# Places 1 to 4 of the first product in halves of two tiles

### Which function is being tuned?

```python
def layernorm(x): return (x - mean(x)) / sqrt(var(x) + 1e-5)       # over the last axis

# x: 4096 x 128, adj: 4096 x 4096, W: 128 x 128, W1: 128 x 16, W2: 16 x 128 x 128, b: 16 x 128, all float32
h = maximum(layernorm(x), 0)
d = sum(adj, axis=1) ** -0.5
x = x + ((adj * d[:, None] * d[None, :]) @ h) @ W.T                # first product with adj
h = maximum(layernorm(x), 0)
node = h @ W1
mixed = einsum('nk,nkf->nf', node, einsum('nc,kcf->nkf', h, W2))
x = x + maximum(adj @ mixed + node @ b, 0)                         # second product with adj
```

### What was edited?

Places 1 to 4 come in two halves. The panel's units are stored a second time in the input `adj_h`, with the columns of tiles 0 and 1 ahead of those of tiles 2 and 3, so that a half is one transfer of 4 KB a partition. For each half the queue issues half the panel, then two far tiles, then two strips. VectorE makes the column sum, the degrees and the strip additions of a half before it turns to the other; ScalarE sums two far tiles, takes the roots and makes two features. TensorE asks for a place's first two row sums near the end of the place before, and for the last two in the middle of step 1 of the place; in the first two steps of a place it leaves out the one chunk that belongs to the place's own group, and makes up for both after the second step, when the second half of the panel has landed. The split of strip 7 (`SPLIT`) is dropped, and the small low parts of w1 and b move from before the first column sum to place 4. The bytes loaded and the products computed stay the same. Cut are access patterns of the split units.

```diff
@@ -59,6 +59,9 @@
 AGAIN = (6, 3)
 
 
+HALVED = (1, 2, 3, 4)
+
+
...
@@ -95,9 +98,9 @@
     LOW = slice(ROOM, 2 * ROOM)
     B_LOW = slice(2 * ROOM, 3 * ROOM)
     SPARE = 5
-
-
-    SPLIT = [G - 1, 2 * G - 1]
+    HC, HG = CH // 2, G // 2
+
+    SPLIT = [G - 1]
     assert F == P and NC == 8 and NU == 8 and G == UJ
 
...
@@ -296,6 +299,10 @@
 
             return adj_u[u * NC * P:(u + 1) * NC * P, :][bass.ds(c * P, P), :]
 
+        def half_source(u, c, h):
+
+            return adj_h[u * NC * P:(u + 1) * NC * P, :][bass.ds(c * P, P), h * UJ * HC:(h + 1) * UJ * HC]
+
         def tile(buf, t):
             return buf[:, t * P:(t + 1) * P]
 
...
@@ -335,9 +342,32 @@
             return max([j + 1 for j in range(k) if strip_base(j) < a + n and a < strip_base(j) + strip_size(j)],
+
+            return buf.rearrange("p (h j i) -> p j h i", h=2, j=n)
+
+        def halves_out(c):
+            return total[c][:, :].rearrange("p (h i) -> p h i", h=2)
+
+        def sums_of(q):
+
+            return (0, 1) if q in HALVED else (None,)
+
+        def sums_until(q, h):
...
@@ -430,10 +475,14 @@
                     a, b_ = (group_at(q) * G + t) * P, (q + kept(q)) * CH
                     sp.dma_start(far_of(q, t), adj[a:a + P, b_:b_ + far_width(q)]).then_inc(s_far[t], 16)
 
-            def load_panel(q):
+            def load_panel(q, h=None):
                 for i, p in enumerate(panel_places(q)):
-                    sp.dma_start(slots[:, UNIT_SLOT[p, q], :],
-                                 unit_source(group_at(p), group_at(q))).then_inc(s_panel[q % 2][i], 16)
+                    slot = slots[:, UNIT_SLOT[p, q], :]
+                    if h is None:
+                        sp.dma_start(slot, unit_source(group_at(p), group_at(q))).then_inc(s_panel[q % 2][0][i], 16)
+                    else:
+                        sp.dma_start(slot[:, h * UJ * HC:(h + 1) * UJ * HC],
+                                     half_source(group_at(p), group_at(q), h)).then_inc(s_panel[q % 2][h][i], 16)
 
             def load_last_rows():
                 for q in range(1, NM - E):
...
@@ -464,32 +513,43 @@
                     load_x(1)
 
 
-            load_panel(1)
-            load_far(1, 0, 2)
+            load_panel(1, 0)
+            load_far(1, 0, HG)
             load_rest_of_first()
-            load_far(1, 2, G)
-            load_strips(G, 2 * G - 1)
+            load_strips(G, G + HG)
+            load_panel(1, 1)
+            load_far(1, HG, G)
+            load_strips(G + HG, 2 * G)
             sp.wait_ge(s_natsum, G)
-            load_panel(2)
-            load_strip(2 * G - 1)
+            load_panel(2, 0)
             sp.wait_ge(s_natsum, 2 * G)
-            load_far(2)
-            load_strips(2 * G, 3 * G)
+            load_far(2, 0, HG)
+            load_strips(2 * G, 2 * G + HG)
+            load_panel(2, 1)
+            load_far(2, HG, G)
+            load_strips(2 * G + HG, 3 * G)
             sp.wait_ge(s_natsum, 3 * G)
-            load_panel(3)
+            load_panel(3, 0)
             sp.wait_ge(s_step, 2 * G)
-            load_far(3)
-            load_strips(3 * G, 4 * G)
+            load_far(3, 0, HG)
+            load_strips(3 * G, 3 * G + HG)
+            load_panel(3, 1)
+            load_far(3, HG, G)
+            load_strips(3 * G + HG, 4 * G)
 
             sp.wait_ge(s_natsum, 4 * G)
-            for q in range(4, NC):
+            sp.wait_ge(s_step, 3 * G)
+            load_panel(4, 0)
+            load_strips(4 * G, 4 * G + HG)
+            load_panel(4, 1)
+            load_x(2)
+            load_strips(4 * G + HG, 5 * G)
+            for q in range(5, NC):
                 if q < NM:
                     sp.wait_ge(s_step, (q - 1) * G)
                 else:
                     sp.wait_ge(s_half, halves_of(q - 2)[1])
                 load_panel(q)
-                if q == 4:
-                    load_x(2)
                 if q == AGAIN[0] - 1:
                     sp.dma_start(slots[:, UNIT_SLOT[AGAIN], :],
...
@@ -597,10 +657,10 @@
             for dst in [w1_hi[:, r:r + K] for r in STACK] + [w1_both[:, 0:K]]:
                 nc.scalar.activation(dst, w1_raw[:, :], ACT.Copy).then_inc(s_w1, 1)
             nc.scalar.activation(b_three[:, :], b_raw[:, :], ACT.Copy).then_inc(s_b, 1)
-            def roots(q):
-                act.wait_ge(s_rows, q)
-                nc.scalar.activation(root[:, q * G:(q + 1) * G], rows[:, q * G:(q + 1) * G], ACT.Sqrt,
-                                     bias=zero[:, 0:1]).then_inc(s_root, 1)
+            def roots(q, h):
+                act.wait_ge(s_rows, sums_until(q, h))
+                mine = slice(q * G + tiles_of(h)[0], q * G + tiles_of(h)[-1] + 1)
+                nc.scalar.activation(root[:, mine], rows[:, mine], ACT.Sqrt, bias=zero[:, 0:1]).then_inc(s_root, 1)
 
             def features_high(q):
...
-                        act.wait_ge(s_far[t], 16 * q)
-                        nc.scalar.activation(far_of(q, t), far_of(q, t), ACT.Copy,
-                                             accum_out=natsum[:, q, t:t + 1]).then_inc(s_natsum, 1)
-                roots(q)
+                for h in sums_of(q):
+                    if q in FAR_SLOT:
+                        for t in tiles_of(h):
+                            act.wait_ge(s_far[t], 16 * q)
+                            nc.scalar.activation(far_of(q, t), far_of(q, t), ACT.Copy,
+                                                 accum_out=natsum[:, q, t:t + 1]).then_inc(s_natsum, 1)
+                    roots(q, h)
+                    if q in HALVED:
+                        act.wait_ge(s_coef, G + sums_until(q, h))
+                        for t in tiles_of(h):
+                            features(q * G + t, q % 2)
                 if q == NM:
 
                     first, end = halves_of(q - 1)
...
                 if q == 4:
                     std_x(2)
                 if q not in CUT:
                     continue
                 features_high(q)
+                if q == AGAIN[0]:
+                    act.wait_ge(s_again, 16)
                 first, end = halves_of(q)
                 if q == NM - 2:
 
...
@@ -882,41 +950,52 @@
                 nc.vector.tensor_tensor(dst, dst, strip_ahead(k)[:, CH:(NM - p) * CH],
                                         ALU.add).then_inc(s_strip_added, 1)
 
-            def column_sum(q):
-
-                first = True
-                for i, p in enumerate(panel_places(q)):
-                    held = slots[:, UNIT_SLOT[p, q], :]
-                    dve.wait_ge(s_panel[q % 2][i], panel_landed(q, i))
-                    low, high = held[:, 0:2 * CH], held[:, 2 * CH:4 * CH]
-                    if first:
-                        then(nc.vector.tensor_tensor(near[:, :], low, high, ALU.add), v)
-                    else:
-                        then(nc.vector.tensor_tensor(near[:, :], near[:, :], low, ALU.add), v)
-                        then(nc.vector.tensor_tensor(near[:, :], near[:, :], high, ALU.add), v)
-                    first = False
-                then(nc.vector.tensor_tensor(near[:, 0:CH], near[:, 0:CH], near[:, CH:2 * CH], ALU.add), v)
-                if q == 2:
-                    add_piece(1)
-                dve.wait_ge(s_strip_added, q * G - (q * G - 1 in SPLIT))
-                nc.vector.tensor_tensor(col_sum[:, :], near[:, 0:CH], part[:, (q - 1) * CH:q * CH],
+            def column_sum(q, h):
+
+                if h is None:
+                    n, mine = CH, slice(0, CH)
+                else:
+                    n, mine = HC, slice(h * HC, (h + 1) * HC)
+                size = UJ * n
+                held = [slots[:, UNIT_SLOT[p, q], (h or 0) * size:((h or 0) + 1) * size] for p in panel_places(q)]
+                for i, part_of in enumerate(held):
+                    dve.wait_ge(s_panel[q % 2][h or 0][i], panel_landed(q, i, h))
+                    if h is None:
+                        low, high = part_of[:, 0:2 * n], part_of[:, 2 * n:4 * n]
+                        if i == 0:
+                            then(nc.vector.tensor_tensor(near[:, :], low, high, ALU.add), v)
+                        else:
+                            then(nc.vector.tensor_tensor(near[:, :], near[:, :], low, ALU.add), v)
+                            then(nc.vector.tensor_tensor(near[:, :], near[:, :], high, ALU.add), v)
+                    elif i == 1:
+                        then(nc.vector.tensor_tensor(near[:, :], held[0], part_of, ALU.add), v)
+                    elif i > 1:
+                        then(nc.vector.tensor_tensor(near[:, :], near[:, :], part_of, ALU.add), v)
+                if h is not None:
+                    then(nc.vector.tensor_tensor(near[:, 0:CH], near[:, 0:CH], near[:, CH:2 * CH], ALU.add), v)
+                then(nc.vector.tensor_tensor(near[:, 0:n], near[:, 0:n], near[:, n:2 * n], ALU.add), v)
+                dve.wait_ge(s_strip_added, q * G - (q == 1 and h == 0))
+                first = (q - 1) * CH + mine.start
```

(178 more changed lines are left out.)

### Where does the old version spend its time?

The page is one execution under the profiler, slowest core; times in us unless marked ns, Lnnn a source line. Parts: engine busy times, 40 slices in busy tenths (PEclk is TensorE's granted clock), DMA queues, the critical chain, the costliest instruction groups (busy, mean ns, idle before and its releaser), DMA issues.

```text
span 575.8 us, 6510 instructions
## 1 busy us (share of the span) xinstructions
PE 523.4 (91%) x1992; PEld 353.9 (61%) x1992; DVE 448.2 (78%) x788; ACT 306.2 (53%) x518; POOL 100.5 (17%) x116
## 2 busy tenths in 40 slices
PE   0742996999999999999999999898999999999997
PEld 0320443444444666776777778675788888887785
DVE  2567786878879667957788989887888888888885
ACT  3344304040104528556576778785666767667663
POOL 0000000000000000024556656888000000000000
PEclk9977799999999999999999999999999999999999
DMA  8999999999777875500000000018899999999931
GB/s 331 430 418 421 378 424 417 418 423 417 305 291 275 313 288 220 220 0 2 0 2 1 1 1 2 1 46 300 314 373 374 378 376 387 368 377 387 393 129 29
DMA packets 25804, 147.25 MB, mean 256 GB/s; under 512 B 2688, under 2 KB 6960, under 8 KB 11568
## 3 DMA queue, kind: packets, MB, share of 16 engines
q1 hardware_dynamic: 21024, 143.66, 63.0%
q10 hardware_dynamic: 4752, 3.24, 1.8%
HBM read 144.80 MB, written 2.10 MB: 255 GB/s over the span
## 4 chain that ended last, share of the span: by engine, by line
PE 64%; DMA 11%; DVE 9%; POOL 7%; ACT 3%; issue 3%; SPq 0%; POOLq 0%; DVEq 0%; ACTq 0%
PE ps L1253 18%; PE ps L1182 15%; PE ps L1259 10%; DMA slots<-adj 6%; PE ps L1236 4%; PE ps L1151 4%; PE ps L1153 4%; PE ps L1152 4%; POOL accs L532 4%; DMA slots<-adj_u 3%; DMA strips<-adj_t 2%; POOL accs L534 2%; DVE slot_r L957 2%; ACT slots L587 1%; PE ps L1134 1%
## 5 line engine op out<-in xcount | busy, mean ns | idle before, releaser
L1060 DVE TENSOR_TENSOR adj_lo<-units,adj_hi 128x2048 fp32r<-128x2048 f32 x64 | 149.3, 2337 | 31.5 <-ACT adj_hi L712 31.4
L712 ACT ACTIVATE adj_hi<-units 128x2048 fp32r<-128x2048 f32 x64 | 122.7, 1921 | 53.9 <-PE ps L1259 53.9
L1182 PE MATMUL ps<-strips,feat 128*128 128x512 f32 x248 | 116.3, 617 | 24.6 <-ACT feat L581 24.6
L1253 PE MATMUL ps<-adj_hi,mixed_hi 128*128 128x512 f32 x256 | 100.8, 394 | 2.4 <-ACT adj_hi L712 2.4
L1182 PEld LDWEIGHTS ps<-strips,feat 128*128 128x128 f32 x248 | 48.8, 199 | 85.3 <-issue 74.6
L1253 PE MATMUL ps<-adj_hi,mixed_lo 128*128 128x512 f32 x256 | 99.9, 390 | 0.0
L532 POOL TENSOR_TENSOR accs<-accs,prods 128x512 f32<-128x512 f32 x32 | 45.3, 1415 | 294.7 <-DVE accs L1050 294.6
L701 ACT ACTIVATE prods<-ps,node 128x128 f32<-128x128 f32 x256 | 69.6, 387 | 16.2 <-PE ps L1153 15.2
L1259 PE MATMUL ps<-adj_lo,mixed_hi 128*128 128x512 f32 x256 | 71.1, 399 | 1.4 <-DVE adj_lo L1060 1.3
L1253 PEld LDWEIGHTS ps<-adj_hi,mixed_hi 128*128 128x128 f32 x256 | 48.1, 188 | 13.4 <-ACT adj_hi L712 3.3
L1259 PEld LDWEIGHTS ps<-adj_lo,mixed_hi 128*128 128x128 f32 x256 | 45.6, 188 | 17.0 <-DVE adj_lo L1060 8.3
(11 more groups left out here) (121 smaller groups left out, 628.9 us busy)
## 6 DMA issues: line engine op xcount, KB each, us to landing
units<-adj_u SPq DMA_DIRECT2D x64, 1024.0 KB, 6.5
slots<-adj_u SPq DMA_DIRECT2D x25, 1024.0 KB, 11.2
slots<-adj SPq DMA_DIRECT2D x4, 2048.0 KB, 17.3
strips<-adj_t SPq DMA_DIRECT2D x5, 1280.0 KB, 17.7
strips<-adj_t SPq DMA_DIRECT2D x4, 1536.0 KB, 24.9
strips<-adj_t SPq DMA_DIRECT2D x3, 1792.0 KB, 21.0
slots<-adj SPq DMA_DIRECT2D x8, 512.0 KB, 18.4
strips<-adj_t SPq DMA_DIRECT2D x4, 1024.0 KB, 14.8
```

The lines of the kernel that those rows point to most:

```text
L712: nc.scalar.activation(adj_hi[u % 2][:, :], unit[u], ACT.Copy).then_inc(s_hi, 1)
L1060: nc.vector.tensor_tensor(adj_lo[u % 2][:, :], unit[u], adj_hi[u % 2][:, :].bitcast(F32), ALU.subtract).then_inc(s_lo, 1)
L1182: ins = nc.tensor.matmul(total[c][:, :], feat[:, k, :], chunk_of(k, c), start=k == 0, stop=False)
L1253: nc.tensor.matmul(out_bank[h][:, :], m, adj_hi[u % 2][:, j * CH:(j + 1) * CH], start=False, stop=False)
```

### What were the times without the change?

| | before |
|---|---|
| median of 3 runs | 582.44 us (580.1 to 582.75) |
| profiled execution, its own time | 577.61 us |
| span of the profile | 575.8 us |
| TensorE busy | 523.4 us (91%) |
| VectorE busy | 448.2 us (78%) |
| ScalarE busy | 306.2 us (53%) |
| read from HBM | 144.80 MB |

### What was predicted before the run?

Loads bound the kernel to about 120 us, TensorE afterwards. Of 16.8 us early idle time, 5.5 us stays and about 9 us is given back, netting about 2.5 us: 579.7 us predicted, range 575.5 to 583.2 us.

### What happened to the run time?

The kernel needs nearly the same time, 0.42% more.

The changed kernel takes 581.71 us (median of 20 runs, 579.54 to 584.6), the kernel before 579.01 us (20 runs, 577.3 to 582.75): a ratio of 1.0042 with an interval of 1.0024 to 1.0059. It is slower by 0.42%. The three runs of before that stood ahead of the prediction had a median of 582.44 us; the larger number of runs puts it 3.4 us lower.

A forecast was written before the change was run, and what follows sets the result against it.

The forecast's parts named there:

- since TensorE is full from 120 us, what is gained by then should carry to the end: TensorE after 120 us: busy throughout, so the net gain of about 2.5 us made before then should last to the end.
- the forecast lead of 2.5 us: TensorE's idle time before 120 us: net gain of 16.8 - 5.5 - 9 = about 2.5 us.
- the extra small degree operations, 1.7 us a place: VectorE, halved places: about 1.7 us more work a place, claimed to fall in its idle time later.
- The first wait: TensorE's wait for the first column sum: from 11.56 to about 5.5 us, as place 1 starts about 6 us earlier.
- The second half of place 1's panel: Panel half (1,1): lands near 67 us, its sum ready near 72 us, where TensorE wants it at 69.
- The loads: Transfers up to about 120 us: they bound the kernel, at a share of 1.01 and 418 GB/s from 80 to 100 us.
- the waits of places 1 and 2: Idle time given back at place 1's second half and place 2's two sums: about 9 us in all.
- 16.8: TensorE's winnable idle time before 120 us: first column sum 11.56 us, a strip 2.43, place 2's features 2.85; together 16.8 us.
- The strongest way to the other side that was named: Up to 120 us: VectorE and loads deliver second halves later, four waits of 4 us each, lower clock follows; about 585 us.
- That only the halves of place 4 cost, and the lead of places 1 to 3 was real: Rival for the follow-up with place 4 whole: 2 to 5 us faster than the kernel before; no chance given.
- That the halved layout of the units or the loads cost the time: Rival for the changed kernel without the statistics, places 5 to 7: within 1.5 us of the changed kernel; no chance given.

### Why was the prediction wrong?

The forecast was 579.7 us from a time before of 582.44 us, that is 2.7 us faster; measured is 2.7 us slower (581.71 against 579.01 us). That 581.71 us lies between the 575.5 and 583.2 us of the forecast is luck: the time before had been taken 3.4 us too high. From 582.44 us that range allowed for at most 0.8 us of loss.

**The main cause.** In the changed kernel VectorE delivers the column sum of place 5 too late. TensorE came to it with a lead of 4.3 us over the kernel before, and waited 6.09 us for it, since the sum was ready at 171.44 us instead of 166.86; then its granted clock was down, and the stretch to place 6 took 26.08 us instead of 22.2 (23.05 less the one chunk that now lies before it). 4.3 - 6.1 - 3.9 = -5.7 us is what it is behind at place 6's row sums (197.58 against 191.89 us), and the two profiled spans differ by 5.4 us. That VectorE is the reason is shown from both sides: with about 5 us of its work (layer norm statistics, a constant in their place) left out at the end of place 4, the changed kernel took 575.28 us, 0.75% less than the kernel before, and the wait was 1.07 us; with 5 us of adds put in ahead of the same sum, the kernel before took 585.54 us, 0.91% more, with a wait of 2.94 us and a low clock behind it as well (0.87, where the changed kernel had 0.85). The same statistics left out of the kernel before changed nothing that can be measured (ratio 0.9988, interval 0.9970 to 1.0006).

**The step that failed: "since TensorE is full from 120 us, what is gained by then should carry to the end".** A busy TensorE says that nobody was late, not by how much they were early. VectorE had finished place 5's sum 1.98 us before TensorE asked; the change asks one chunk (0.86 us) later in its work, which makes the room 2.84 us. Against that room stood a lead of 4.3 us and a sum that came 4.6 us later: 4.3 + 4.6 - 2.8 = 6.1 us, the measured wait. Had VectorE got no slower, about 1.5 us of the lead would still have been waited away (an estimate from the same numbers); the forecast lead of 2.5 us would have fitted. Where the wait was nearly gone, in the changed kernel without the statistics, the lead did carry: 4.1 us at place 6, 4.5 us in the span. So what should have been worked out is when VectorE delivers at each later hand-over, not the busy share.

**The step behind it, which decides: that the extra small degree operations, 1.7 us a place, would fall in VectorE's idle time later.** The prediction had the size about right (1.6 us a place by these traces) and the place wrong. From 47 us to the end of place 5's sum VectorE is busy for 105.66 us instead of 99.24, 6.4 us more, while its idle time fell by only 1.8 us, so the sum is 4.6 us later. Its idle time before was 8.3 us for ScalarE's sums of far tiles and 5.7 us for loads; in its stead the changed kernel has seven waits, 8.5 us together, for TensorE's row sums, since each half goes to TensorE and comes back, and TensorE takes it in only where its step allows. In place 4 alone VectorE needs, from the start of the column sum to the start of the next, 29.8 us (133.93 to 163.72) instead of 27.0 (132.18 to 159.14), 0.7 us of it the small low parts that the change moved there.

**What was right.** The first wait was forecast to shrink from 11.56 to about 5.5 us, and measured 5.74. The second half of place 1's panel was to be summed near 72 us, and was at 71.2. The loads moved at 411 to 422 GB/s from 20 to 120 us, as reckoned.

**A term that was mis-sized: the waits of places 1 and 2.** About 9 us were put down for them (3 us, then twice 2 us, were named, which add up to 7). The trace has 2.14 us for place 2's first half, 0.93 us for a strip ahead of place 1 and none for the other halves, so that 16.8 - 5.7 - 0.9 - 2.1 = 8 us of idle time were won. Yet the lead was only 4.2 us when TensorE asked for place 3's row sums (at 115.39 us after, one chunk of 0.86 us further on in its work than at 118.71 us before). Most of the rest went into TensorE's clock, which the sum left out. The eight matmul records that follow the wait of 2.14 us take 6.70 us, eight of the same kind at full clock 3.60 us: 3.1 us, more than the wait itself. And the 32 records from 54.72 us on take 16.48 us at a clock of 0.85, so that TensorE came to place 1's second half at 71.25 us, just as its sum was ready, and not at 69. So the forecast lead of 2.5 us was near the measured 4.2 by two errors that offset each other.

**The strongest way to the other side that was named** had VectorE and the loads late in all second halves before 120 us, and the lower clock behind. It was the right engine and the right clock, in the wrong place: none of the four second halves made TensorE wait, the whole sum after them did.

**Rivals.** That only the halves of place 4 cost, and the lead of places 1 to 3 was real, fell: with place 4 whole the kernel took 581.72 us (ratio 1.0032), and TensorE waited 4.67 us for place 4's sum instead, which VectorE had ready at 143.81 us, as in the kernel before (143.76 us). That the halved layout of the units or the loads cost the time fell too, since the changed kernel without the statistics keeps both and is 0.75% faster. With only place 1 in halves it took 578.09 us (ratio 0.9968): step 3 starts 6.3 us earlier, and place 2's sum is then waited for 8.53 us. Where that kernel's gain of 0.3% comes from was not seen.

**Prices.** VectorE's adds in these traces take 1.22 us for 1024 columns, 0.69 us for 512 and 0.42 us for 256. The Trainium skill, "VectorE: DVE Perf Modes", in its section on the TRN2 errata, gives for an fp32 add of two tensors (N + 151) / 0.96 ns; by that, as an estimate, the three would be 1.22, 0.69 and 0.42 us, and the traces agree. So halving the last adds and the degree operations does not halve their time: the round of a half's degrees, from the row sums' return to the coefficients, takes 1.9 us (140.85 to 142.72), that of a whole place's 1.9 us too (173.40 to 175.29).

**The clock.** In the trace after, TensorE's granted clock from 160 to 180 us is 0.74, partly at the lower level (1.2 GHz) and partly at the higher (2.4 GHz), behind an idle time of 6.09 us. The Trainium skill, "TensorE: Matmul & The Clock Gate", in its section on oscillation, says that idle gaps of TensorE bring the lower clock back; here it agrees, and with the wait gone (1.07 us) the clock is 1.00 in the same stretch.

**What stays open.** The medians differ by 2.7 us and the profiled executions by 5.5. Two further executions of the unchanged early part, in the kernels of the added adds and of the left-out statistics, reached place 2's row sums at 94.63 and 92.42 us, with clocks of 0.75 and 0.91 from 80 to 100 us, against 90.34 us and 1.00 in the trace before. So that trace was a quick one in its early part, and the usual lead at place 5 is probably larger; by how much was not measured. Nor was it tried what the moved low parts (0.7 us of VectorE at place 4) cost by themselves.

### What carries over to other kernels?

When a change gives the bottleneck engine a lead, list for every later hand-over how long its input had been ready when it asked, and whether that input moves along with the lead. In the kernel before the numbers are 0.05 us at place 4, 1.98 us at place 5 and 3.84 us at place 6; at place 7 TensorE waits 0.18 us, but that sum follows TensorE's own place 6 and moves with it (15.67 us from one to the other before, 15.84 us after). The change halved place 4, so place 5's 1.98 us, and 0.86 us for the later asking, were the room that was left; with place 4 whole its 0.05 us was the limit, and 4.67 us were waited there. Then add to each what the change costs the engine that delivers. Splitting a stage into halves shortens the first wait, but adds fixed costs and round trips on the helping engine; if that engine's own chain is nearly continuous, its next undivided job comes late. A few us of work ahead of a late sum can be free in one schedule and cost more than its length in another, since the wait also lowers the matmul clock behind it.

### What did the runs show of the hardware?

Short idle times of TensorE can cost again behind them, in the granted clock: 3.9 us behind a wait of 6.09 us, 2.5 us behind 4.67 us, 3.4 us behind 2.94 us, about 3.1 us behind 2.14 us. The cost does not grow with the length of the wait in these four. At the place of the 2.14 us, two variants of the changed kernel waited 2.22 and 2.58 us, and the same eight records took 5.11 and 5.38 us: 1.5 and 1.8 us more than the 3.60 us at full clock. Nor is it certain: in the trace before, waits of 2.43 and 2.85 us between 86 and 98 us left the clock at 1.00, while two other executions of the same early part, with a first wait of 3.67 and 2.24 us, had 0.75 and 0.91 there. A wait of 1.07 us left it at 1.00. So two executions of one kernel differ by some us, and a wait that is shortened but not ended may bring less than its length.
